# The first-half product of node tile 9 behind the last edge sums of a two-layer graph network

### What is the reference?

```python
h = jnp.maximum(_layernorm(x), 0.0)
edge_feat = jnp.concatenate([h[src], h[dst], edge_attr], axis=-1)
e = mish(edge_feat @ W1 + b1)
messages = mish(e @ W2 + b2)
agg = jax.ops.segment_sum(messages, dst, num_segments=1250)
u = mish(jnp.concatenate([h, agg], axis=-1) @ W3 + b3)
y = h + (u @ W4 + b4)
out = x + layernorm(y) * gamma + beta
```

### Which lines change?

Two calls move within the program for the last group; no instruction is added, removed or resized. On TensorE, the twelve matmuls of tile 9 move from the end of step GROUPS to behind the last step, which holds the three sums of the last group. On VectorE, the row of tile 9 moves from between the last messages and the last three additions to behind those additions.

```diff
@@ pe_program, step
                 edge_products(i, d + 3, 3)
             if there(j, 1):
                 transposes(i, d + 1, 3)
-            if j == GROUPS:
-                third_products(NT - 1, NT)
-
         third_products(Z3_EARLY, 5)
@@ pe_program
             eng.wait_ge(z3_at, Z3_LATE)
             steps(eng, step, 1, GROUPS + 1)
+            third_products(NT - 1, NT)
             eng.wait_ge(wx_in[TG - 1], 16 * GROUPS)
@@ dve_program, last_sums
                 eng.tensor_tensor(U2[:, s, own], U2[:, s, own], X2[:, s, own], ALU.mult).then_inc(msg, 1)
-            third_rows(NT - 1, NT)
             for k in range(n):
                 sum_up(0, GROUPS - 1, k)
+            third_rows(NT - 1, NT)
```

### Where does the old version spend its time?

The page is one execution under the profiler, slowest core; times in us unless marked ns, Lnnn a source line. Parts: engine busy times, 40 slices in busy tenths (PEclk is TensorE's granted clock), DMA queues, the critical chain, the costliest instruction groups (busy, mean ns, idle before and its releaser), DMA issues. The chain is left out here.

```text
span 1482.5 us, 23448 instructions
## 1 busy us (share of the span) xinstructions
PE 1357.7 (92%) x7382; PEld 1137.0 (77%) x7382; DVE 1011.1 (68%) x1843; ACT 863.0 (58%) x759; POOL 513.7 (35%) x536
## 2 busy tenths in 40 slices
PE   3788888999999699799999999999999999999783
PEld 2777777777777477578888888888888888888672
DVE  7777777454444664677777777777777777776247
ACT  8200000333333221688888888888888888888462
POOL 1677776030000004533333333333333333324351
PEclk9999999999999799999999999999999999999996
DMA  6577776222222565333333333333332333330402
GB/s 148 166 206 207 206 220 198 72 78 73 76 72 78 178 202 148 110 89 90 89 89 90 89 92 93 89 88 88 88 88 88 90 89 88 90 111 2 120 1 69
DMA packets 69409, 161.34 MB, mean 109 GB/s; under 512 B 13233, under 2 KB 13785, under 8 KB 69357
## 3 DMA queue, kind: packets, MB, share of 16 engines
q0 software_dynamic: 26800, 87.84, 20.6%
q1 hardware_dynamic: 42076, 72.70, 16.9%
q10 hardware_dynamic: 480, 0.18, 0.1%
HBM read 144.21 MB, written 16.45 MB: 108 GB/s over the span
## 5 line engine op out<-in xcount | busy, mean ns | idle before, releaser
L1514 POOL DMA_INDIRECT X<-xa_rows,src_idx x167 | 160.8, 963 | 473.4 <-DVE U L1355 411.7
L1125 PE MATMUL pz<-w_hi,h_hi 128*128 128x512 f32 x668 | 270.9, 406 | 1.1 <-DVE X L1372 1.1
L1125 PE MATMUL pz<-w_hi,h_lo 128*128 128x512 f32 x668 | 262.0, 392 | 0.0
L1125 PE MATMUL pz<-w_lo,h_hi 128*128 128x512 f32 x668 | 261.1, 391 | 0.0
L455 ACT ACTIVATE wb_hi<-coef 128x512 fp32r<-128x512 f32 x64 | 40.5, 633 | 353.1 <-PEq L512 209.4
L336 PE MATMUL l_ps<-S,rows 128*128 128x128 f32 x1344 | 185.3, 286 | 31.3 <-DMA rows<-h_rows,src_idx 14.3
L336 PEld LDWEIGHTS l_ps<-S,rows 128*128 128x128 f32 x1344 | 163.5, 194 | 53.0 <-issue 41.1
L1355 DVE TENSOR_TENSOR U<-U,X 128x2048 f32<-128x2048 f32 (+1 forms) x83 | 189.0, 2277 | 5.0 <-ACT U L1255 4.8
L330 POOL DMA_INDIRECT rows<-h_rows,src_idx x168 | 162.7, 969 | 61.1 <-PE l_ps L336 33.4
L1132 PEld LDWEIGHTS pg<-one,U 128*128 128x128 f32 x1336 | 166.5, 191 | 10.6 <-issue 0.5
L1362 DVE TENSOR_TENSOR h_lo<-pt,h_hi 128x512 fp32r<-128x512 f32 x167 | 115.1, 689 | 78.3 <-ACT h_hi L1264 58.4
(11 more groups left out here) (191 smaller groups left out, 2340.2 us busy)
## 6 DMA issues: line engine op xcount, KB each, us to landing
coef<-in_bases SPq DMA_DIRECT2D x64, 256.0 KB, 2.6
ea<-in_edge_attr SPq DMA_DIRECT2D x84, 128.0 KB, 2.6
wx<-xb_parts SPq DMA_DIRECT2D x168, 64.0 KB, 1.8
xb_parts<-parts_b SPq DMA_DIRECT2D x10, 448.0 KB
w1ab<-in_w SPq DMA_DIRECT2D x4, 1024.0 KB, 6.6
h_rows<-h SPq DMA_DIRECT2D x8, 448.0 KB
rows<-h_rows,src_idx POOLq DMA_INDIRECT x168, 3.7
dst_b<-in_dst_e SPq DMA_DIRECT2D x42, 64.0 KB, 2.3
```

What stands on the lines that cost most here:

```text
L1125: mm = eng.matmul(pz2[:, k % 2, :], part[:, k % 2, c * P:(c + 1) * P], w[:, c, :], start=(n == 0), stop=(n == 3 * KC - 1))
L1514: eng.indirect_dma_start(X[:, s, k * D:(k + 1) * D], None, xa_rows, bass.IndirectOffsetOnAxis(ap=src_idx[:, t:t + 1], axis=0))\
```

### What were the times without the change?

| | before |
|---|---|
| median of 3 runs | 1483.25 us (1481.03 to 1483.51) |
| the profiled execution's own time | 1484.25 us |
| its span | 1482.5 us |
| TensorE (PE) busy | 1357.7 us, 92% |
| VectorE (DVE) busy | 1011.1 us, 68% |
| ScalarE (ACT) busy | 863.0 us, 58% |
| GpSimd (POOL) busy | 513.7 us, 35% |

### What happened to the run time?

Run time stayed within half a per cent, up by 0.33%.

The changed kernel is slower: 1484.80 us as the median of 20 executions (1482.98 to 1491.35), against 1479.47 us for the kernel before, also over 20 executions (1474.80 to 1486.59). The ratio is 1.0033, with a 95% interval from 1.0022 to 1.0044 (ratios here are estimates from all executions, not quotients of the medians), so the change costs about 4.9 us (0.0033 x 1479.47; 3.3 to 6.5 us by the interval). On a second chip the ratio was 1.0016 (1.0000 to 1.0031). The kernel before scatters by over 10 us from execution to execution, and the three executions known before the prediction lay in the upper half of that.

A forecast was written before the change was run, and what follows sets the result against it. The prediction took TensorE to bound the time where the change acts. It summed the cost to +1.3 us or +1.7 us, depending on which engine releases the node stage, took +1.5 us, and forecast 1484.8 us, within 1482.4 to 1487.0.

The forecast's parts named there:

- the term of the clock: End of edge stage and node stage start: the existing half-clock stretch of 4.0 us was left as is, no clock cost added.
- a clear loss: Whole kernel: slower by over 0.2%, chance 0.14.
- the strongest way to a slower end: Last sums and tile 9: clock already at 0.50, their 5.6 us taking up to twice as long, time near 1488 us.
- the new idle time of 1.2 us: TensorE ahead of the last three sums: a new gap of 1.2 us that could bring the clock down to 0.50.
- The prediction's sum for the reordering alone: End of edge stage: TensorE ends 1.3 us later, the idle time that tile 9 had filled.
- the sums come earlier: Last three sums on TensorE: 1.5 us earlier, earning nothing since the node stage can't begin before tile 9's row.
- The half-clock stretch at the start of the node stage: Behind the edge stage: 4.0 us at half the clock, cost left as it is since TensorE's preceding idle time stays similar.
- Row or TensorE as the releaser: Node stage start: +1.3 us if TensorE's end releases it, +1.7 us if VectorE's does; +1.5 us taken.
- The forecast of 1484.8 us: Whole kernel: +1.5 us, or 0.1%, within 1482.4 to 1487.0; chance of a time within 0.2% 0.82.

### Why was the prediction wrong about the change, though its time was met?

**The main cause.** The change costs about 4.9 us (ratio 1.0033, from 1.0022 to 1.0044) because TensorE's granted clock falls from 2.4 to 1.2 GHz at the end of the edge stage. There TensorE forms four sums of messages, with matmuls of only 16 columns, in 3.64 us. Before, the twelve matmuls of 128x512 that make up tile 9 followed at once, and then the last three sums. With tile 9 moved to the end, nothing dense follows the four sums: the clock falls before the last three sums start, and these and tile 9 run at a granted clock of 0.50 to 0.54. In the traces the last sums then take 5.30 us instead of 2.75, and tile 9 takes 5.25 us instead of 3.03. That is 4.8 us (4.3 us in a second trace of the changed kernel), and with the later place of tile 9 it makes TensorE end 6.2 us later (11.14 against 4.92 us after VectorE begins to multiply the last messages). With twelve dense matmuls put back ahead of the last sums, and tile 9 left at the end, the clock stayed at 1.00 in the trace, the sums took 2.75 us, and TensorE ended 2.9 to 3.4 us earlier although it did more. The mean granted clock over many executions points the same way: that kernel averaged 0.9786, as did the kernel before on the same chip, while the changed kernel averaged 0.9762 against 0.9773 on another chip (standard errors of the differences 0.0006 and 0.0004). The whole kernel's time is too scattered to show the gain over the changed kernel: 1483.79 us with the dense matmuls put back, a ratio of 1.0023 (1.0004 to 1.0042) to the kernel before.

**How far dense matmuls protect the clock.** Not always. With only VectorE's row moved, TensorE's order was that of before, and the clock still fell, about 1.1 us after tile 9 had begun; but it was back for the last sums, and TensorE ended 1.5 us later instead of 6.2 (6.47 instead of 4.92 us). In the four traces with dense matmuls right behind the four sums, two showed no fall before TensorE's end, one showed one only 0.2 us before that end, and one showed this short fall. In the four traces without, the clock fell each time before the last three sums began, and these took 5.28 to 5.30 us. Why the fall comes in one execution of the same order and not in another is open.

**The step that failed: the clock.** The prediction took TensorE's clock after the change as that of before, which put the term of the clock at nothing, and gave a clear loss a chance of 0.14 only. The term measured 4.8 us. The prediction did name a fall of the clock for the last sums and tile 9 as the strongest way to a slower end, at up to 5.6 us more, and that is what came. Its rows gave no ground for the low chance: in them the four sums were followed at once by dense matmuls, so they say nothing of the clock without these.

**The reason given for that way was wrong too.** The prediction laid it to the new idle time of 1.2 us ahead of the last sums (1.3 us in the trace). With that time filled by six more products of 16 columns, TensorE was busy in 1.60 of 1.60 us, and the clock fell in that very stretch (a mean of 0.82) and stayed at 0.50 for the last sums; the kernel took 1488.09 us, a ratio of 1.0035 (1.0015 to 1.0055). In a second trace of the changed kernel the clock fell as the four sums ended, with the idle time hardly begun. Idle time is not needed for the fall. The Trainium skill, in the section "Part 1: The HAM clock gate (the "warmup" mystery)" of the page "TensorE: Matmul & The Clock Gate", says that a block of the chip sets the clock by how busy TensorE has been recently. The runs agree in that what ran just before the fall decided, but the busy time in the profile did not tell it, since it counted the small products as fully busy.

**The terms that held.** The prediction's sum for the reordering alone was +1.3 us at TensorE's end: the idle time ahead of the last sums that tile 9 had filled. In the traces, 6.2 us less the 4.8 us of the clock leaves 1.4 us. With the dense matmuls ahead of the sums, TensorE ended at 7.79 us, which is the 4.93 us of before plus 2.87 us for the twelve added matmuls, so the new place of tile 9 costs nothing by itself where TensorE has no idle time. That the sums come earlier earned nothing, as forecast: the node stage waited for all of the edge stage, 3.3 us after TensorE's end (1383.05 to 1386.38) in the changed kernel and in the one before (1380.13 to 1383.40). The half-clock stretch at the start of the node stage stayed, as assumed (4.0 us at 0.50 in both traces).

**Row or TensorE as the releaser.** The prediction left open whether TensorE's end or VectorE's row for tile 9 lets the node stage begin (+1.3 or +1.7 us), and it stays open. With only the row moved, the node stage began 2.54 us after the row's end and 3.50 us after TensorE's. The latter was 3.18 to 3.50 us over all eight traces, and 3.50 us also in a trace of the kernel before, so nothing shows that the moved row delayed it.

**Why the time was met all the same.** The forecast of 1484.8 us was 1.5 us on top of 1483.25 us, the median of three executions. Over 20 executions the kernel before takes 1479.47 us. The change's cost, forecast too small by over 3 us, and the base, too high by 3.8 us, cancelled. The met time is luck.

**Why the mean cost may lie below that of the traces.** A second trace of the kernel before, on another chip, and the trace of the changed kernel differ by 5.4 us in span (1476.9 and 1482.3). The last messages' multiplication began at 1372.50 and 1371.91, which is 0.6 us in favour of the changed kernel; the distance from there to the node stage was 8.43 and 14.47 us, 6.0 us against it; and the node stage took 95.97 and 95.92 us. So in this pair all of the difference lies at the border. The 6.0 us lie within the interval of the measured cost (3.3 to 6.5 us), but above its middle, and above the lower ratio of 1.0016 (1.0000 to 1.0031) on the second chip. The two traces of the kernel before may be of executions that lose little clock: their mean granted clock is 0.979 and 0.980, while 29 executions on the second chip averaged 0.9773 and 17 on the third, where the second trace was taken, averaged 0.9786. On the second chip the time went with it: the eight executions at 0.975 and 0.976 took 1486.7 us on average, the five at 0.979 and 0.980 took 1479.9 us. If the kernel before loses some of this clock at the border, as it did with only the row moved, the mean cost of the change is below the 6 us of this pair. Neither trace of the kernel before shows a fall there that cost time, so how often it happens is open.

### What carries over to other kernels?

TensorE's clock fell here behind a row of narrow matmuls that the profile shows as busy, even where TensorE was not idle for a moment; with dense matmuls right behind that row it held in three of four traces up to the last 0.2 us, and in the fourth the fall was short. So dense matmuls that can run at any time are better left between groups of narrow ones than gathered behind them. Before work is moved, read the granted clock over the stretch that it leaves, and not only over the one that it enters. And where a forecast is a small step on top of a median of three, the scatter of that median belongs in the forecast.

### What did the runs show of the hardware that was not expected?

Leaving out 2.87 us of matmuls made TensorE end 1.1 us later (6.04 instead of 4.92 us after the same event), and adding twelve matmuls to the changed kernel made it end 2.9 to 3.4 us earlier, both through the clock.

In the node stage VectorE multiplies two tensors of 125x1024 beside GpSimd's ten additions. In the first trace of before these were the lines of the timeline:

```profile
1428.82 1.23 DVE L1883 TENSOR_TENSOR U<-U,Z 125x1024 f32<-125x1024 f32 x1 [4.68 <-ACT U L1799]
...
1442.97 7.29 DVE L1883 TENSOR_TENSOR U<-U,Z 125x1024 f32<-125x1024 f32 x1 [5.57 <-ACT U L1799]
...
1436.71 12.46 POOL L1838 TENSOR_TENSOR x<-x,rows 125x512 f32<-125x512 f32 x10
```

The same multiplication took 1.23 us ahead of the additions and 7.29 us among them; in the other seven traces it took 2.37 to 2.40 us among them, with GpSimd starting some 6.25 us ahead of it as here. In the slow case GpSimd's ten additions took 12.46 us, in the others 13.88 to 13.90 us. The second trace of the same kernel shows 2.40 us, so the 4.9 us are no part of the change. They help to explain why the first pair of spans was equal: in that trace of before the node stage was 3.2 us longer than after, and the last messages' multiplication began 3.3 us later (1375.21 against 1371.91), which together outweigh the border's 6.3 us. The Trainium skill, in the section "Key points" of the page "GPSIMD Engine Reference", says that GpSimd shares its SBUF interfaces with VectorE and that VectorE's instructions with two SBUF inputs contend for them. Both operands here lie in SBUF, and the traces agree in that the multiplication was slower among the additions each time; why it took 7.29 us once stays open.
